# Sort stage of a graph kernel: slots summed ahead of the projections, features copied in slices, ten lane steps on VectorE

### What is the reference?

```python
x = x + gnn(layernorm(x), src, dst, edge_attr_20, edge_weight, edge_attr_3, ...)
#   xs = x[:, :C] @ W_in2f_s ; xv = einsum(x[:, C:], W_in2f_v)      # node projections -> node_tab
#   h = shifted_softplus(f_ij @ Wf1 + bf1); W = (h @ Wf2 + bf2) * rcut_ij   # per edge
#   agg = segment_sum(x_ij, idx_i)                                   # edges summed per node
#   S, V = products of agg with W1, W2
x = x + ffn(layernorm(x))                                            # 16 experts, top 2
```

### Which lines change?

All 20 planes are added before the first projection; the inversion step of each projection follows one place later, and the last one behind all of them. The copy of the features becomes ten slices of 17 columns, one behind each projected chunk, and the wait for the features' load moves ahead of that loop. `FULL` goes from 8 to 10: VectorE makes the lanes of ten steps, ScalarE of 24.

```diff
-FULL = NC - 2
+FULL = NC
+SLICE = EC // NC
...
-            sp.wait_ge(s_recf, 1)
+            sp.wait_ge(s_recf, NC)
...
-            act.wait_ge(s_eain, 32)
-            nc.scalar.copy(rec_all[:, :, 0:NRBF], ea).then_inc(s_recf, 1)
...
+            def copy_features_of(c):
+
+                nc.scalar.copy(rec_all[:, bass.ds(SLICE * c, SLICE), 0:NRBF],
+                               ea[:, bass.ds(SLICE * c, SLICE), :]).then_inc(s_recf, 1)
...
                 copy_tab(c, b, n)
+                copy_features_of(c)
+            act.wait_ge(s_eain, 32)
             ahead(act, NC, project)
...
+            slots_of(0, NB)
+            pe.wait_ge(s_cum_le, 1)
+            mm(ps[0:1, 0, 128:128 + SLOTCOLS], ones[0:NB, 0:1], cum_le[:], start=True, stop=True).then_inc(s_bucket, 1)
             xn_T(0, 0)
             project(0, 0, 0, lambda k: True)
-            slots_of(0, NB // 2)
-            project(1, 1, 0, lambda k: True)
-            slots_of(NB // 2, NB)
-            pe.wait_ge(s_cum_le, 1)
-            mm(ps[0:1, 0, 128:128 + SLOTCOLS], ones[0:NB, 0:1], cum_le[:], start=True, stop=True).then_inc(s_bucket, 1)
-            for c in range(2, NC):
+            for c in range(1, NC):
                 project(c, c % 2, c // 2, lambda k, c=c: c + k < NC)
-                invert(c - 2, c % 2, False)
+                invert(c - 1, (c - 1) % 2, False)
+            invert(NC - 1, (NC - 1) % 2, False)
```

### What did one profiled run look like?

One profiled execution on the slowest core, in us unless ns is written; L12 is line 12 of the kernel. 1 busy time (PEld: TensorE's weight loads), 2 busy tenths in 40 slices (PEclk: granted clock), 3 DMA queues, 4 the chain that ended last, 5 costly groups with the idle time before them and its releaser, 6 DMA issues.

```text
span 917.6 us, 15343 instructions
## 1 busy us (share of the span) xinstructions
PE 774.9 (84%) x3814; PEld 408.8 (45%) x3860; DVE 679.6 (74%) x2009; ACT 421.6 (46%) x1110; POOL 519.4 (57%) x525
## 2 busy tenths in 40 slices
PE   0586559999999999999999999998965599999991
PEld 0462234444444444444444444446644466555550
DVE  7599739999999999999999999996745222222220
ACT  0459835555565555656555555554352022221220
POOL 9100077777777777777777777730000357777762
PEclk9998969999999999999999999999977599999996
DMA  9229624333333333333333333440221258988976
GB/s 198 71 89 251 219 80 118 100 99 100 110 111 110 104 99 98 98 103 114 106 111 99 98 98 98 107 95 12 68 90 57 66 143 231 219 221 223 224 171 150
DMA packets 55892, 113.70 MB, mean 124 GB/s; under 512 B 11915, under 2 KB 24415, under 8 KB 55527
## 3 DMA queue, kind: packets, MB, share of 16 engines
q0 software_dynamic: 31472, 72.02, 31.0%
q1 hardware_dynamic: 23833, 41.09, 15.6%
q10 hardware_dynamic: 552, 0.17, 0.1%
HBM read 87.36 MB, written 23.82 MB: 121 GB/s over the span
## 4 chain that ended last, share of the span: by engine, by line
DVE 40%; PE 31%; issue 15%; DVEq 4%; ACT 3%; DMA 2%; SPq 2%; POOL 2%; ACTq 0%; POOLq 0%
PE ps L1470 9%; PE ps L1455 8%; DVE work L994 6%; DVE shared L1002 6%; DVE region L1027 5%; DVE work L1006 5%; DVE work L1000 5%; ACT shared L715 3%; PE ps L1311 2%; DVE shared L1013 2%; PE ps L1297 2%; DVE shared L997 2%; PE ps L1442 2%; DVE onehot L1036 1%; DMA region<-in_edge_attr_dram 1%
## 5 line engine op out<-in xcount | busy, mean ns | idle before, releaser
L1311 PE MATMUL ps<-shared,onehot 128*64 128x256 f32 x1480 | 200.5, 391 | 18.4 <-ACT shared L749 8.7
L1297 PE MATMUL ps<-wf,work 128*128 128x512 f32 x370 | 205.2, 637 | 10.4 <-DVE work L980 7.2
L749 ACT ACTIVATE shared<-shared,work 128x128 f32<-128x128 f32 x555 | 176.7, 390 | 75.7 <-DVE shared L997 75.7
L567 POOL DMA_INDIRECT shared<-node_tab,work x185 | 177.6, 960 | 57.2 <-issue 51.5
L557 POOL DMA_INDIRECT work<-edge_tab,idx x144 | 147.1, 1022 | 55.1 <-issue 30.8
L1311 PEld LDWEIGHTS ps<-shared,onehot 128*64 128x64 f32 x1480 | 93.9, 136 | 155.1 <-issue 131.1
L1027 DVE TENSOR_TENSOR region<-region,ps 128x512 f32 x185 | 124.3, 672 | 0.8 <-DVE region L1027 0.4
L603 POOL DMA_INDIRECT shared<-y_tab,eidx x48 | 48.0, 1001 | 130.7 <-DVE eidx L1166 112.8
L1002 DVE TENSOR_TENSOR shared<-ps,shared 128x384 f32<-128x384 f32 x185 | 100.6, 544 | 0.0
L616 POOL DMA_INDIRECT sum_tab<-shared,sidx x48 | 77.5, 1615 | 40.4 <-DMA sum_tab<-shared,sidx 18.2
L557 POOL DMA_INDIRECT work<-edge_tab,idx_all x41 | 41.6, 1016 | 98.8 <-DVE idx_all L969 86.6
(11 more groups left out here) (232 smaller groups left out, 1131.2 us busy)
## 6 DMA issues: line engine op xcount, KB each, us to landing
we<-in_L_ffn_w_dram SPq DMA_DIRECT2D x32, 512.0 KB, 5.4
region<-zero SPq DMA_DIRECT2D x1, 5120.0 KB, 31.9
shared<-node_tab,work POOLq DMA_INDIRECT x185
out_dram<-sum_tab SPq DMA_DIRECT2D x1, 2500.0 KB, 9.9
edge_tab<-shared SPq DMA_DIRECT2D x1, 2380.0 KB
work<-edge_tab,idx POOLq DMA_INDIRECT x144, 2.5
x<-in_x_dram SPq DMA_DIRECT2D x1, 2240.0 KB
node_tab<-tab_sb SPq DMA_DIRECT2D x10, 224.0 KB
```

What stands on the lines that cost most here:

```text
L567: nc.gpsimd.indirect_dma_start(xg[:, slot, :, :].rearrange("p a c -> p (a c)"), None, node_tab, bass.IndirectOffsetOnAxis(ap=rec_u[:, m4, ...
L749: ins = nc.scalar.activation(msg[:, t, 5 + i, :], msg[:, t, 8, :], ACT.Copy, scale=rec[:, m4, t, R_U + i:R_U + i + 1])
L1297: mm(ps[:, t % 2, :], h[:, b, 128 * t:128 * t + 128], wf2[:].rearrange("p g c -> p (g c)"), start=True, stop=False)
L1311: ins = mm(ps[COLS * half:COLS * half + COLS, 2 + t, 256 * part:256 * part + 256], lanes, msg[:, t, 4 * half + 2 * part:4 * half + 2 * par ...
```

### How long did it take before?

| what | before |
|---|---|
| median of the timed runs | 919.41 us |
| the profiled execution | 919.37 us, span 917.6 us |
| TensorE / VectorE / ScalarE busy | 774.9 / 679.6 / 421.6 us |
| ScalarE's copy of all features (L664) | starts 30.78 us, takes 3.03 us, 3.84 us idle before it, released by the features' DMA |
| ScalarE's idle time before a copy of a transposed chunk, from the fifth on | 0.65 to 0.67 us each |
| store of the edge records issued (L434) | 70.18 us |
| inverted index written (L969) | 111.96 us |

### What was expected?

The prediction took the chain up to the inverted index to bound the kernel: 8.2 us of wait gained less 1.9 us for two exchanged steps gives 6.3 us, for a time of 913.1 us, range 911.3 to 915.2 us.

### Faster or slower?

New time over old: 0.992, so faster.

Over ten runs each the changed kernel took 913.67 us (median; 910.0 to 916.31) against 921.06 us for the kernel before on the same chips: a ratio of 0.992, with an interval of 0.990 to 0.994. That is 7.4 us, with an interval of 5.5 to 9.2 us. The profiled execution took 914.64 us, span 912.9 us.

A forecast was written before the change was run, and what follows sets the result against it.

The forecast's parts named there:

- The chain: Up to the inverted index: one chain, the edge loop only behind it, so its gain should pass whole to the end.
- The wait that goes: VectorE's wait of 8.94 us for TensorE's sum of planes: VectorE should go on at about 37.5, not 45.75, 8.2 us earlier.
- a lag of 0.7 us: TensorE's sum should end about 0.7 us behind VectorE's planes, because its first products run below full rate.
- The steps that are exchanged: Two inversion steps change from ScalarE's lanes, 1.48 us each, to VectorE's, 2.42 us each: a cost of 1.9 us.
- The copy in slices: Slices, each about a tenth of 3.03 us plus a start, should fit ScalarE's idle 0.66 us per chunk.
- The store of the edge records: It should go out some 3 us earlier, so that its transfers do not reach into the first gathers.
- The way to the other side: TensorE and ScalarE pace the ten steps at some 3.1 us, not 2.42; gain eaten, about 920 us; no separate chance given.
- The sum: Net gain of the whole change: 8.2 us less 1.9 us, 6.3 us.

### Why was the prediction right?

The main cause is the order of TensorE's program. Before, VectorE had all planes of slot numbers ready and stood 8.94 us waiting, because TensorE, which runs its program in order, had two projections ahead of the sum, and the first of them waited for ScalarE. In the timeline of TensorE before, the first transposition stands behind 6.10 us of idle time that ended with ScalarE's normalization (L672):

```profile
34.58 1.93 PE L1211 MATMUL ps<-ident,xn 125*128 125x125 f32 x8 [6.10 <-ACT xn L672]
```

With the planes ahead of all projections, VectorE waits 0.69 us. The kernel with the new order but with the features' copy left whole and in front ran at 0.9905 of before (0.9879 to 0.993), as fast as the whole change at 0.992 (0.990 to 0.994). With the old order and ten steps on VectorE, but no slices, it ran at 1.0005 (0.9983 to 1.0027), so it is the order that carries the gain.

**The chain.** The forecast held that the stage up to the inverted index is one chain and that its gain reaches the end whole. In the two traces the stage shrank by 6.01 us (82.65 to 76.64). From the index to the last gather of the edge loop it took 486.38 us in both, and 486.25 to 486.31 in four variants, so the loop keeps all of the gain. Behind the loop single executions scatter by several us (the stretch from the index to the end took 805.13 to 813.33 us in six traces), and there only the timed runs can tell: 7.4 us (5.5 to 9.2) for the whole change.

**The wait that goes: forecast 8.2 us.** The sum was read 16.44 us behind the first plane before and 8.18 us after, 8.26 us gained. The forecast of a lag of 0.7 us behind the planes, for TensorE's slow first passes, met 0.69 us in this trace. That exactness was luck: with the same program order two other kernels read the sum 8.92 and 9.52 us behind the first plane, after waits of 1.43 and 2.02 us.

**The steps that are exchanged: forecast a cost of 1.9 us.** Ten steps on VectorE held 2.42 us each (40.93 to 65.10 us). From the reading of the sum to the index the three kernels with ten such steps took 68.46, 67.92 and 68.12 us, the three with eight 66.21, 66.64 and 66.32 us; the means differ by 1.78 us. In both groups the old and the new order of TensorE's program stand side by side, so the later place of the inversion steps cost nothing that shows here. Between the two traces of before and after alone the cost is 2.25 us: VectorE's steps took 4.82 us more, and the steps on ScalarE's pace gave back 2.57 and not 2 x 1.48 = 2.96 us. With the new order and eight steps the kernel took 0.9896 of before (0.9871 to 0.9921); that agrees, but such a difference is too small for the timed runs.

**The copy in slices: forecast that it fits, and that order and slices together take the sum's hold-ups out of the way.** It fits: 0.48 us a slice, ScalarE's idle time before the copy of a transposed chunk falls from 0.66 to 0.28 us, and VectorE's pace is unchanged. But the forecast did not tell the two remedies apart, and the order alone removes the wait for ScalarE too. Slices alone, in the old order, brought the reading from 16.44 to 12.39 us behind the first plane and the kernel to 0.997 (0.9949 to 0.9992). Order and ten steps together, with no slices, brought it from 17.45 us (ten steps alone, old order) to 9.52 us, 7.9 us; in each of these single executions TensorE's first passes can move the reading by some 1 us. The two gains, 4.05 and 7.9 us, are not added: both remove the same wait, and once the sum does not stand behind a projection, it no longer matters when ScalarE normalizes.

**The store of the edge records: forecast some 3 us earlier, clear of the first gathers.** Counted from the first plane it was issued at 37.45 instead of 40.87 us, 3.4 us earlier. The DMA engines fell idle between 109 and 110 us before and between 107 and 108 us after, and the first gather was issued at 112.61 and 108.38 us. So it holds, with less room than before.

**The way to the other side.** TensorE and ScalarE were to set a pace of 3.1 us a step. They did not: the inversions of the ten steps came every 2.42 us.

**The sum.** 8.2 - 1.9 = 6.3 us stood in the forecast; the traces give 6.0 us for the stage and the timed runs 7.4 us, with 5.5 to 9.2 us as the interval. The 6.0 us lie inside that interval. The timed gain is above that of the trace in the two variants with the new order too: 8.7 us (6.4 to 11.1) against a stage shorter by 5.2 with the copy whole, 9.6 us (7.3 to 11.9) against 7.1 with eight steps. A part may lie in the one trace of the kernel before, since another kernel with the old order read the sum 1.0 us later; the rest stays open. That the measured 913.67 us came so near to the forecast 913.1 is luck in part: the forecast started from 919.41 us, the kernel before took 921.06 over ten runs, and this 1.65 us and the 1.1 us of added gain nearly cancel. So of the three parts of the change one carries it, one is needless beside it, and one costs some 1.8 us.

### What carries over to other kernels?

When an engine waits for another that is not at its limit, look at what stands ahead of the awaited work in that engine's own program; here moving 20 planes ahead of two projections gave 8 us, and the projections were not missed where they went. Before adding up two remedies, ask whether they shorten the same wait: alone they gave 4.05 and 7.9 us, together 8.26. To compare stages of different executions, count from an event inside the chain, not from the start: here loads alone moved the first plane between 28.00 and 31.08 us.

### What did the runs show of the hardware?

TensorE's first passes after it had stood idle were slow for a length of time that changed from one execution to the next. The planes' sum has 40 passes, two for each plane, and apart from two short products ahead of it TensorE had stood idle for 8.19 us in the changed kernel and for 6.53 us in the one with the same order and the copy in front. By the views of the sum (duration in ns: least, median, greatest) in the changed kernel

```profile
L1250 PE MATMUL ps<-region,ident x40: 305/308/648, 31.5 to 38.8; 125*125 125x170 f32 x40
```

and in the one with the copy in front

```profile
L1245 PE MATMUL ps<-region,ident x40: 305/446/650, 29.9 to 38.5; 125*125 125x170 f32 x40
```

the greatest is twice the least, and in the second more of the passes are slow; the whole sum took 7.63 and 8.97 us. The busy time of the sum's passes by windows of the changed kernel (PE, PEld, granted clock, DMA; a pass that lies in two windows counts in both) shows when the pace changes:

```profile
33.00:35.00 2.00, 2.00 (x10) 2.00 (x9) 1.00 0.00 0
35.00:37.00 2.00, 2.00 (x16) 2.00 (x15) 1.00 0.00 0
```

The sums that took 7.63, 8.97 and 8.38 us under one order agree with that. It is a scatter of about 1.3 us in a stage that everything behind it waits for. The old order has it too: there the first ten planes took 3.22, 3.45 and 4.37 us in three executions.
